# Two expert rounds run as one pipeline, without a drain between them

## The edit

Loops 0 and 1 become one loop, and loops 2 and 3 another. A unit of the next round takes its turn right behind the last unit of the round before; the pair runs for its units and two turns. Side work keeps its order: `keep` of the second round and the gathers of the first are placed relative to the join, and pieces that do not fit go to the stage behind. In each four places one more scatter is issued, and all scatters have to be out before the join. SyncE waits for them two turns ahead of the join and then loads the next round's first three units, ahead of the last stores. At the join TensorE and VectorE take the transpose behind the down products.

```diff
@@ -94,6 +94,7 @@
 NM, PAIR_COLS = 2, SUBS * HPG * VW
 GATHER_STEPS = (9, 4)
 SCATTER_STEPS = (3, 4)
+LOOP_SCATTERS = 4
 ROUTE_WAIT, ROUTE_TURNS = 4, {"rroot": 1, "rnorm": 2, "rext": 1, "rscore": 0, "rtop": 2}
 FACTORS_AT = {30: (0, 4, 1), 58: (1, 0, 2), 81: (1, 2, 1)}
 PAD = P // HPG
@@ -423,6 +424,8 @@
         later.setdefault(n + 4, []).append(("cadd", r, at))
         if at % TPG == TPG - 1:
             later.setdefault(n + 5, []).append(("cstat", r, at // TPG))
+    for n, piece in k.e_carried[0]:
+        later.setdefault(n, []).append(piece)
     for n, groups in FACTORS_AT.items():
         later.setdefault(n, []).append(("lfac",) + groups)
     routes, scatters = [], []
@@ -485,67 +488,88 @@
     fill(k.l_left)
 
 
+def unit_at(r, q):
+
+    if 0 <= q < UNITS[r]:
+        return r, q
+    if UNITS[r] <= q < UNITS[r] + UNITS[r + 1]:
+        return r + 1, q - UNITS[r]
+    return None
+
+
+def turns_of(r):
+    return UNITS[r] + UNITS[r + 1] + DOWN_LAG
+
+
 def unit_width(r, u):
     return min(UNIT, SLOT_TILES[r] - u * UNIT)
 
 
 def plan_loop(k, r):
 
-    slots = [[] for _ in range(2 * (UNITS[r] + 3))]
+    turns, second_at = turns_of(r), 2 * UNITS[r]
+    gathers_at = second_at + 2 * DOWN_LAG
+    slots, k.e_carried[r] = [[] for _ in range(2 * turns)], []
+
+    def put(n, piece):
+        if n < len(slots):
+            slots[n].append(piece)
+        else:
+            k.e_carried[r].append((n - len(slots), piece))
+
     for g in range(SIZES[r] // TPG):
-        slots[(26 if r % 2 == 0 else 5) + 4 * g].append(("keep", r, g))
-    works = []
+        put(26 + 4 * g, ("keep", r, g))
+    for g in range(SIZES[r + 1] // TPG):
+        put(second_at + 5 + 4 * g, ("keep", r + 1, g))
+    for n, piece in enumerate(transfers("gath", r)[:LOOP_TILES * TOPK]):
+        put(gathers_at + n, piece)
+    for at in range(LOOP_TILES):
+        n = gathers_at + TOPK * at + 5
+        put(n, ("cadd", r, at))
+        if at % TPG == TPG - 1:
+            put(n + 1, ("out" if r else "cstat", r, at // TPG))
+            if r == 0:
+                put(n + 2, ("lfac", 0, at // TPG, 1))
+            if r == 0 and at < 2 * TPG:
+                put(n + 3, ("lnorm", at // TPG))
     if r == 0:
-        works = k.a_left
-    elif r == 2:
+        works, k.l_more = k.a_left, sorted(linear_prepare(0), key=lambda one: one[1][0] not in ("lxt", "lz", "lv"))
+    else:
         works = [list(route_part(3, 2, 4)) + list(route_slots(3))]
-    else:
-        for n, piece in enumerate(transfers("gath", r - 1)[:LOOP_TILES * TOPK]):
-            slots[n].append(piece)
-        for at in range(LOOP_TILES):
-            n = TOPK * at + 5
-            slots[n].append(("cadd", r - 1, at))
-            if at % TPG == TPG - 1:
-                slots[n + 1].append(("cstat" if r == 1 else "out", r - 1, at // TPG))
-                if r == 1:
-                    slots[n + 2].append(("lfac", 0, at // TPG, 1))
-                if r == 1 and at < 2 * TPG:
-                    slots[n + 3].append(("lnorm", at // TPG))
-        if r == 1:
-            k.l_more = sorted(linear_prepare(0), key=lambda one: one[1][0] not in ("lxt", "lz", "lv"))
-    scatters = []
+    scatters, prepared = [], False
     for n, out in enumerate(slots):
-        if r == 0 or r == 2:
+        if n < second_at:
             out += turn_of(works, 4)
-            out += scatters if n == len(slots) - 1 else scatters[:1]
-            scatters = scatters[1:]
+            some = 1 + (n % LOOP_SCATTERS == 0) if n < second_at - 1 else len(scatters)
+            out += scatters[:some]
+            scatters = scatters[some:]
             if ("stats", BATCH - 1, HALVES - 1) in out:
                 works.insert(0, [(OTHER, ("factors", TILES - TPG, TILES))] + list(side_mix(SIDE_MIXES - 1)))
             if ("ms", SIDE_MIXES - 1) in out:
                 works.append(list(route_part(1, 1, 3)) + list(route_slots(1)))
             if ("rplace", r + 1) in out:
                 scatters = transfers("scat", r + 1)
-        elif r == 1 and ("lnorm", 0) in [piece for one in slots[:n] for piece in one]:
-            if k.l_more[0][1][0] not in ("lexp", "lln") or n >= 2 * (UNITS[r] + 1):
-                out.append(k.l_more.pop(0)[1])
-    assert not works and (r != 2 or ("rweight", 3) in [piece for one in slots for piece in one])
-    plan = [(slots[2 * u], slots[2 * u + 1]) for u in range(UNITS[r] + 3)]
+        elif prepared and (k.l_more[0][1][0] not in ("lexp", "lln") or n > 2 * (turns - DOWN_LAG)):
+            out.append(k.l_more.pop(0)[1])
+        prepared = prepared or ("lnorm", 0) in out
+    assert not works and not scatters and any(("rweight", r + 1) in one for one in slots)
+    plan = [(slots[2 * q], slots[2 * q + 1]) for q in range(turns)]
     k.e_plan[r] = plan
-    for u in range(UNITS[r] + 3):
-        first, second = plan[u]
-        if u < UNITS[r]:
-            k.banks.fill(("egt", r, u), 0)
+    for q in range(turns):
+        first, second = plan[q]
+        if at := unit_at(r, q):
+            k.banks.fill(("egt",) + at, 0)
         for piece in first:
             if key := bank_key(piece):
                 k.banks.fill(key, SIDE_BANK)
-        if 0 <= u - 1 < UNITS[r]:
-            for i in range(unit_width(r, u - 1)):
-                k.banks.fill(("eup", r, u - 1, i), 2 + 2 * ((u - 1) % 2) + i)
+        if at := unit_at(r, q - 1):
+            for i in range(unit_width(*at)):
+                k.banks.fill(("eup",) + at + (i,), 2 + 2 * ((q - 1) % 2) + i)
         for piece in second:
             if key := bank_key(piece):
                 k.banks.fill(key, SIDE_BANK)
-        if 0 <= u - DOWN_LAG < UNITS[r]:
-            k.banks.fill(("edown", r, u - DOWN_LAG), DOWN_BANKS[(u - DOWN_LAG) % 2])
+        if at := unit_at(r, q - DOWN_LAG):
+            k.banks.fill(("edown",) + at, DOWN_BANKS[(q - DOWN_LAG) % 2])
 
 
 
...
-def pe_loop(T, k, r):
+def pe_loop(T, k, first_round):
...
-    for u in range(UNITS[r] + 3):
-        first, second = k.e_plan[r][u]
-        if u < UNITS[r]:
-            for i in range(unit_width(r, u)):
-                j = u * UNIT + i
-                offset[u, i] = T.value_load(k.moe.offsets[0:1, r % 2, j:j + 1], min_val=0, max_val=(EXPERTS - 1) * EXPERT_COLS)
-            turn(u)
+    for q in range(turns_of(first_round)):
+        first, second = k.e_plan[first_round][q]
+        if q != UNITS[first_round] and (at := unit_at(first_round, q)):
+            turn(*at)
         for piece in first:
             side(piece)
-        if 0 <= u - 1 < UNITS[r]:
-            up(u - 1)
+        if at := unit_at(first_round, q - 1):
+            up(*at)
         for piece in second:
             side(piece)
-        if 0 <= u - DOWN_LAG < UNITS[r]:
-            down(u - DOWN_LAG)
+        if at := unit_at(first_round, q - DOWN_LAG):
+            down(*at)
+        if q == UNITS[first_round]:
+            turn(*unit_at(first_round, q))
...
-    def weights(u):
+    def weights(q):
+        r, u = unit_at(first_round, q)
+        if u == 0:
+            V.wait_ge(k.e_offsets, r + 1)
         if unit_width(r, u) < UNIT:
             return
-        if u >= NB:
-            bank, n = k.use["eup", r, u - NB, UNIT - 1]
+        if q >= NB:
+            last, last_u = unit_at(first_round, q - NB)
+            bank, n = k.use["eup", last, last_u, unit_width(last, last_u) - 1]
             V.wait_ge(k.full[bank], n + 1)
         offset = V.value_load(k.moe.offsets[0:1, r % 2, u * UNIT + 1:u * UNIT + 2], min_val=0,
                               max_val=(EXPERTS - 1) * EXPERT_COLS)
-        V.tensor_copy(d.up[u % NB][1], w[:, bass.ds(offset, 2 * HIDDEN)]).then_inc(k.e_weights_dve, 1)
+        V.tensor_copy(d.up[q % NB][1], w[:, bass.ds(offset, 2 * HIDDEN)]).then_inc(k.e_weights_dve, 1)
...
-def pool_follow(G, k, r, u, second):
-
-    key = ("eup", r, u - 1, 0) if second else ("egt", r, u)
-    if key in k.use:
-        bank, n = k.use[key]
+        if at := unit_at(first_round, q - DOWN_LAG):
+            down(*at)
+
+
+def pool_follow(G, k, r, q, second):
+
+    if at := unit_at(r, q - second):
+        bank, n = k.use[("eup",) + at + (0,) if second else ("egt",) + at]
         G.wait_ge(k.full[bank], n + 1)
 
 
@@ -1992,43 +2028,56 @@
...
-def sp_loop(S, k, r, result):
+def sp_loop(S, k, first_round, result):
     d = k.loop
     side = sp_route(S, k, result)
-    slots, results = (k.dram[name][r % 2].rearrange("(n p) c -> p n c", p=P) for name in ("slots", "results"))
-
-    def load(u):
+
+    def tiles(name, r):
+        return k.dram[name][r % 2].rearrange("(n p) c -> p n c", p=P)
+
+    def load(r, u):
         if loads_through(r, u) > 1:
             before = ("egt", r, u - NG) if u >= NG else ("egt", r - 1, u + UNITS[r - 1] - NG)
             bank, n = k.use[before]
             S.wait_ge(k.full[bank], n + 1)
         S.dma_start(k.moe.gathered[:, u % NG, 0:unit_width(r, u), :],
```

(117 more changed lines are left out.)

4 lines of the change are left out of this document (2 added, 2 removed).

## The program it belongs to

```python
x = x + 0.5 * _L0_ffn_ref(_layernorm(x), ...)
x = x + _L0_attn_ref(_layernorm(x), ...)
x = x + 0.5 * _L0_ffn_ref(_layernorm(x), ...)
x = x + 0.5 * _L1_ffn_ref(_layernorm(x), ...)   # expert rounds 0 and 1
x = x + _L1_attn_ref(_layernorm(x), ...)
x = x + 0.5 * _L1_ffn_ref(_layernorm(x), ...)   # expert rounds 2 and 3
...
def _L1_ffn_ref(x, norm_scale, w_router, w_up, w_down):
    xn = rms_norm(x, norm_scale)
    scores_topk, idx = jax.lax.top_k(xn @ w_router.T, 2)     # of 8 experts
    weights = jax.nn.softmax(scores_topk, axis=-1)
    u, gate = jnp.split(moe_linear(xf, ids, w_up), 2, axis=-1)  # 128 -> 2 x 256
    down = moe_linear(u * jax.nn.silu(gate), ids, w_down)       # 256 -> 128
    return jnp.sum(down * weights, axis=-2) + x
```

## Baseline

| | |
|---|---|
| time, median of 3 runs | 1228.27 us (1226.06 to 1232.11) |
| the profiled execution's own time | 1231.04 us |
| its span | 1229.2 us |
| PE busy (share of the span) | 1004.5 us (82%) |
| DVE, ACT, POOL busy | 628.9, 786.6, 435.6 us |
| chain that ended last | PE 45%, DVE 19%, ACT 18%, issue 6%, POOL 5%, DMA 3% |
| mean granted clock of TensorE | 0.92 |

### Profiler output for the unedited kernel

The page is one execution under the profiler, slowest core; times in us unless marked ns, Lnnn a source line. Parts: engine busy times, 40 slices in busy tenths (PEclk is TensorE's granted clock), DMA queues, the critical chain, the costliest instruction groups (busy, mean ns, idle before and its releaser), DMA issues.

```text
span 1229.2 us, 24365 instructions
## 1 busy us (share of the span) xinstructions
PE 1004.5 (82%) x9118; PEld 538.5 (44%) x9150; DVE 628.9 (51%) x1874; ACT 786.6 (64%) x1178; POOL 435.6 (35%) x425
## 2 busy tenths in 40 slices
PE   4679898899999999999887988788889766887930
PEld 3432222322222332222177878444545445887830
DVE  5545748543644334303156446777778624544632
ACT  2557788889999999999834645654555312465510
POOL 4121213121102222635011555455532761364545
PEclk9878999999999999999999989898999786998975
DMA  5360811810158103001012333100000111233522
GB/s 157 77 91 18 129 23 36 121 15 2 35 87 184 49 1 116 25 29 38 7 43 60 109 102 88 46 19 21 18 9 1 33 35 43 85 104 109 140 69 66
DMA packets 85355, 74.97 MB, mean 61 GB/s; under 512 B 11960, under 2 KB 79416, under 8 KB 84344
## 3 DMA queue, kind: packets, MB, share of 16 engines
q1 hardware_dynamic: 75444, 55.61, 20.2%
q0 software_dynamic: 8192, 16.79, 4.9%
q10 hardware_dynamic: 1604, 0.99, 0.3%
HBM read 39.28 MB, written 33.95 MB: 60 GB/s over the span
## 4 chain that ended last, share of the span: by engine, by line
PE 45%; DVE 19%; ACT 18%; issue 6%; POOL 5%; DMA 3%; another core or an unknown queue 2%; DVEq 1%; SPq 1%; ACTq 0%; POOLq 0%
ACT attn_probs L1368 16%; PE ps L1825 9%; PE ps L1073 8%; PE ps L816 5%; PE ps L1056 5%; PE ps L1839 4%; POOL moe_back L1765 3%; PE ps L636 3%; PE ps L2145 2%; DVE lin_scores L2273 2%; PE ps L1810 1%; PE ps L2069 1%; DMA stack<-qk_parts 1%; PE ps L2159 1%
## 5 line engine op out<-in xcount | busy, mean ns | idle before, releaser
L1368 ACT ACTIVATE attn_probs<-ps 128x1024 f32<-128x1024 f32 x512 | 481.2, 1083 | 61.7 <-PE ps L1056 61.1
L1073 PE MATMUL ps<-attn_probs,attn_v 128*18 128x512 f32 x2048 | 274.2, 607 | 5.2 <-DVE room L1319 4.4
L1754 POOL DMA_INDIRECT slots<-moe_xr,moe_slot x128 | 125.2, 978 | 153.4 <-issue 74.1
L1056 PE MATMUL ps<-stack 50*128 50x512 bf16 x1024 | 169.2, 389 | 12.2 <-DMA stack<-qk_parts 2.8
L1765 POOL DMA_INDIRECT moe_back<-results,moe_slot x128 | 124.5, 973 | 97.7 <-PE ps L1810 30.7
L1056 PEld LDWEIGHTS ps<-stack 50*128 50x128 bf16 x1024 | 36.1, 94 | 254.4 <-ACT attn_probs L1368 233.4
L1825 PE MATMUL ps<-lin_scores 128*128 128x128 f32 x960 | 130.6, 290 | 0.0
L1948 ACT ACTIVATE lin_scores<-ps 128x256 f32<-128x256 f32 x156 | 56.8, 381 | 106.3 <-PE ps L1825 83.2
L1825 PEld LDWEIGHTS ps<-lin_scores 128*128 128x128 f32 x960 | 123.9, 206 | 1.7 <-issue 0.8
L1839 PE MATMUL ps<-stack,lin_scores 128*128 x624 | 86.6, 282 | 6.1 <-DVE lin_scores L1890 4.8
L1839 PEld LDWEIGHTS ps<-stack,lin_scores 128*128 128x128 f32 x624 | 78.2, 196 | 9.6 <-issue 9.6
(11 more groups left out here) (237 smaller groups left out, 1479.0 us busy)
## 6 DMA issues: line engine op xcount, KB each, us to landing
moe_gathered<-slots SPq DMA_DIRECT2D x76, 128.0 KB
results<-lin_heads_out SPq DMA_DIRECT2D x76, 128.0 KB
stack<-qk_parts SPq DMA_DIRECT2D x36, 256.0 KB, 9.2
qk_parts<-moe_xr SPq DMA_DIRECT2D x32, 128.0 KB, 2.4
qk_parts<-moe_xr SPq DMA_DIRECT2D x16, 192.0 KB, 11.4
stack<-in_expert_w SPq DMA_DIRECT2D x1, 3072.0 KB
slots<-zeros SPq DMA_DIRECT2D x1, 3008.0 KB, 12.7
slots<-zeros SPq DMA_DIRECT2D x1, 2496.0 KB, 21.7
```

Of the source, the lines that this page charges most:

```text
L1056: instruction = T.matmul(k.ps[:, SCORE_BANKS[i % 3][s], :], d.stack[b % 2][rows, 1, pair, kt * P:(kt + 1) * P], d.stack[b % 2][rows, 0, pa ...
L1073: instruction = T.matmul(k.ps[32 * j:32 * j + STRIP, PV_BANK, :], d.v[:, b % 2, kt, first:first + STRIP], d.probs[:, n % A_PROBS, j * BANK ...
L1368: A.activation(d.probs[:, n % A_PROBS, 2 * e * BANK:2 * (e + 1) * BANK], k.ps[:, banks[0]:banks[1] + 1, :].rearrange("p a n -> p (a n)"), ...
L1754: G.indirect_dma_start(out=k.dram["slots"][half][0:SLOT_TILES[r] * P], out_offset=bass.IndirectOffsetOnAxis(ap=d.slot[:, FIRST[r] + at, c: ...
```

## A guess before measuring

TensorE was taken to set the pace inside the expert rounds and run dry between them; 5 + 2 us and 7 + 2 us at the joins, 16 us, less 3 us, gave about 13 us gained: 1215 us, range 1207 to 1223.

## On the chip

Change in run time: +0.36%.

The changed kernel takes 1231.30 us (median of 34 runs, 1222.75 to 1241.20) against 1226.11 us before (34 runs, 1219.04 to 1232.37). The ratio is 1.0036, 95% interval 1.0020 to 1.0052: about 4.4 us slower by the ratio (the medians lie 5.2 us apart), where 13 us were to be gained. The run of 1241.20 us counts as slow and is left out of the ratio. The one profiled execution of it took 1226.48 us, near the lower end of its runs, and that of before 1231.04 us, near the upper end, so the two pages alone would tell the opposite; they are read here stage by stage.

The account below looks back on a forecast made before the run.

Parts of the forecast that it names:

- GpSimd's own pace: In the expert rounds: 1.27 us per scatter, so 2.5 in a turn (3.2 us) run slightly behind TensorE.
- all other give-backs: Late eviction staying, 6 us from last scatter to transpose remaining, round 0's gathers ending perhaps 1 us later; 3 us off.
- The late eviction of ScalarE at the second join: A 3.94 us eviction with no partner shown, which may stay wherever it falls; no price of its own.
- The sum for the two joins: Idle time and lower clock removed at both joins between rounds: 5 + 2 and 7 + 2 us, 16 us.
- The two terms: First join 5 + 2 us, second join 7 + 2 us: TensorE's idle time plus slower matmuls at a lower clock.
- the 2 us of clock at the first join: After the first join's wait, matmuls slowed by the fallen granted clock were to cost another 2 us.
- The last stretch of gathers: The final stretch, with gathers alone, was to stay as it is.
- The strongest way to the other side: Scatters lag, SyncE blocks, TensorE waits at both joins as before, linear stage starts behind its gathers: 1231 us; slower 0.04.
- The rival that the clock gave it back: Raised with the repeat of the changed kernel: the loss sits elsewhere, such as lower granted clock in linear attention; no chance given.

## Review

### Why the prediction was wrong

**The main cause.** The change was to close the gaps between two expert rounds, and it did: in two traces each, the first join (from the last unit's transposes to those of the fifth unit of the next round) went from 23.7 to 16.2 us and the second from 25.6 to 17.3 us. To have the rows of the next round ready in time, it also issues GpSimd's scatters closer, five in four places instead of four. That alone, put into the kernel before, made it 0.81% slower (1233.58 against 1225.23 us, interval 0.52 to 1.11%), 8 to 10 us. The cost is not GpSimd's time. While indirect transfers are issued behind one another, many of the signals by which TensorE releases ScalarE, VectorE and GpSimd arrive late (118 of 169 beside such transfers in the changed kernel's first trace, by up to 4.6 us; none of 153 away from them), and TensorE then waits for what they should have done: the second halves of rounds 0 and 2 grew from 37.3 to 43.7 us and from 31.9 to 38.8 us, 13 us together. With half of the scatters left out in two rounds and everything else as changed, the kernel took 1219.18 us, 10 us less than the changed kernel beside it (1228.95 us). The pipelining itself is worth something: with the closer scatters in both, it makes the kernel about 5 us faster (1.0036 against 1.0081 of the time before). The closer scatters take more than that back. Without them it gains nothing either: pipelined, with one scatter in a place, the kernel took 1225.61 us (ratio 1.0014, interval 0.9986 to 1.0041), as the next round's loads then wait for the last scatters.

**The step that failed.** The prediction allowed for the closer scatters as a matter of GpSimd's own pace: 1.27 us each, so 2.5 in a turn run slightly behind TensorE, with 3 us taken off for this and all other give-backs. The pace was right (0.96 us and 0.30 us between two). What it does to others was not in the sum. Without slack GpSimd issues runs of three to six, and beside them the signals for three engines come late. That term measured 13 us in two stretches of the traces, not a part of 3. The rows of the kernel before already held the sign. The late eviction of ScalarE at the second join (3.94 us, no partner shown), which the prediction noted and gave no price, waits for a down product of TensorE that ends at 1104.54 us by the profile; its signal comes at 1107.75 us, 3.2 us late, beside a run of five scatters.

**What was right.** The sum for the two joins was 16 us; the traces give 7.5 + 8.3 = 15.8 us. The two terms agree less well than their sum: 7 and 9 us were predicted, and no row was given for the 2 us of clock at the first join. The clock came along nearly as said: the lower level falls in the second join for 10.2 and 6.8 us in the two traces of the kernel before, and for none and 3.4 us in those of the changed kernel. The last stretch of gathers stayed at 56.2 us.

**The strongest way to the other side** was named as scatters that lag, with TensorE waiting at the joins as long as before, at 1231 us. That is the measured time, by luck: the mechanism is another, as TensorE waits ahead of the joins, not at them. Only with one scatter a place did the loads come late, with joins of 21.1 and 22.8 us (1225.61 us in all, level with before).

**The rival that the clock gave it back.** Fewer pauses might have cost granted clock elsewhere. Over the timed runs (12 and 31) the mean clock was 0.927 with the change and 0.924 without: no.

**A smaller loss, half shown.** In the changed kernel the gathers of the round before start late, since they wait for the last stores, and in round 3 most pairs then follow their transposes by some 2.7 us, where before the lag grew from 0.7 to 2.6 us. The stretches of rounds 1 and 3 under them took 42.9 and 48.4 us instead of 41.5 and 47.2. Begun one turn later they took 40.1 and 47.1 us, but the kernel as a whole was no faster (1.0043 of before), so what this phase costs in the end stays open.

**What stays open.** The six stretches sum to 207.2 us before and 207.3 us changed, while the times differ by 4.4 us. From the start of round 0 to the end of the span it is the same: 620.5 and 614.7 us before, 615.4 and 619.9 us changed. So the traces show why the 13 us did not come; that the kernel became slower shows in the timed runs alone. Among the kernels made for this study the sums and the times agree to about 3 us; the traces of before lie 4 to 7 us too high beside all of them, also beside the one that differs from before in the scatters alone (5.6 us by the sums, 9.9 us by the ratio). Two traces of a kernel whose time varies by 13 us from run to run don't settle that. Nor is it settled by what path the transfers delay TensorE: the traces show only that signals, or the matmuls that carry them, end later than modelled, and that they do so beside indirect transfers.

### What to carry to other kernels

An engine with a third of its time in use is not free: ask what its instructions do to the signals of the others, not only whether it keeps up. Before side work is packed closer to be ready in time, try the packing alone in the old kernel; here it would have shown 8 to 10 us of loss in one experiment. When indirect transfers must be ready by a join, have fewer of them (10 us here), or try to spread them singly or in pairs from as early as their addresses are known, which was not tried here. Read the turn times of the loop that carries them, not only the gap that they were to close. A wait in the old trace for which no partner is shown deserves a look at what else runs in those microseconds.

### What the runs showed of the hardware

I had not expected that indirect transfers issued by GpSimd delay the signals of TensorE. In the traces of the kernel before, of the closer scatters alone and of the changed kernel, 301 to 322 signals each in the expert rounds: none was more than 0.5 us late away from such transfers, and near them about half (78 of 162) to more than two thirds (118 of 169) were, up to 4.6 us. The release mostly came 0.7 to 1.2 us after the last span of a run. With single transfers the mean was 0.1 to 0.3 us, with runs of four 1.2 to 1.6 us; runs of five and six vary from 0.4 to 1.4 us, so length alone does not set it. VectorE's and ScalarE's own signals beside the same runs were not late (at most 0.02 us).

A scatter's span tells little of when its data is there: in the changed kernel's first join the last one ended at 710.94 us, its last landing came at 714.14 us and the load that waited for it was issued at 714.15 us, 3.2 us later. With one scatter in a place the same took 1.3 us at the second join (1097.37 to 1098.67 us). The page Perfetto Trace Analysis of the Trainium skill (Summary: the profiler window per engine type) says that the span of a DMA issued by GpSimd ends with its descriptors and that the movement of data is not in it; the trace agrees.
